# The first projection as seven block products in three passes, and the cross keys' exponentials and copies in halves

### Which function is being tuned?

```
def attn(h):                                  # h = layernorm(x), the first sublayer
    qkv = clip(einsum('bsd,ed->bse', h, Wqkv), -8, 8)      # [16, 128, 3072]
    q, k, v = split(qkv); q, k = layer_norm(q), layer_norm(k)
    ...                                       # causal ALiBi attention, 32 heads of 32
    return einsum('bsd,ed->bse', out, Wout)
def xattn(q, k, v):                           # k = v = ctx_4096, 8 heads of 64
    qh, kh, vh = Wq q, Wk k, Wv v
    qh = softmax(qh, axis=-2) * SCALE
    kh = softmax(kh, axis=-1)
    context = kh vh^T; out = Wo (context^T qh) + bo
    return out / norm(out) * g * sqrt(128)
x = x + attn(layernorm(x)); x = x + xattn(layernorm(x), ctx, ctx); x = x + ffn(layernorm(x))
```

### What does the change do?

`qkv_phase` is rewritten. A pass makes 1024 of the 3072 output columns, and goes through the 16 row tiles in 8 pairs. A pair of tiles (256 rows), the 1024 inputs and the 1024 columns are each cut in two, and the eight block products are made from seven products of sums (each 4 blocks of the contraction by three hi/lo terms: 12 matmuls of 128x512). The sums of the rows are made by GpSimd for every pair, the sums of the weights by VectorE and GpSimd for every pass, and every operand is split in high and low parts, for the rows again in every pass, since the turned rows go to HBM (`xt`) in the first pass and are read back in the others. The chained products share PSUM banks: ScalarE copies ("snaps") the bank between products, and VectorE adds, clips, and the results are stored in 512 KB. The output projection's weights are split, all of them, in the last pair of this stage.

In `attention_phase` the exponential of a cross-key tile, the transposes after it and the copy into `kT` are each done in two halves of 512 columns with a semaphore step for each; the sum of the exponentials becomes the sum of two. The loading and splitting of half of the output weights ahead of the first turn is gone.

```diff
@@ -135,13 +76,11 @@
         enter, run_feed_forward = feed_forward(nc, place, pb, sem, shift, w13, s13, w2, s2, shifts, x2, xt, xd, hid, out)
         constants(nc, sem, ident, half_neg)
+        with ExitStack() as ph:
+            w_hi, w_lo = qkv_phase(nc, place, pb, sem, ph, x, w_attn, qkv, xt, ident, half_neg, ln_stats, ln_moments)
         with ExitStack() as both:
-            w_hi = [sb(f"w_hi{i}", [P, KT, N], F32R, both) for i in range(2)]
-            w_lo = [sb(f"w_lo{i}", [P, KT, N], F32R, both) for i in range(2)]
-            with ExitStack() as ph:
-                qkv_phase(nc, sb, pb, sem, holds, ph, x, w_attn, qkv, ident, half_neg, ln_stats, ln_moments,
-                          w_hi, w_lo)
+            sb("output_projection", [P, 4, KT, N], F32R, both)
             with ExitStack() as ph:
                 finish_rows = attention_phase(nc, sb, pb, sem, holds, ph, x, ctx_kv, w_attn, qkv, x2, xt, q_w, q_b, k_w,
                                               k_b, wqk, wv, wo, bo, g, ident, half_neg, w_hi, w_lo, enter)
...
+def qkv_phase(nc, place, pb, sem, ph, x, w_attn, qkv, xt, ident, half_neg, ln_stats, ln_moments):
+    HK = KT // 2
+    KB = 1024
+    PAIRS = NB // 2
+    PASSES = 3
+    ALL = PASSES * PAIRS
+    r_hi = [place(f"qr_hi{j}", [P, HK, N], F32R, 16 * j * KB) for j in range(7)]
+    r_lo = [place(f"qr_lo{j}", [P, HK, N], F32R, (16 * j + 8) * KB) for j in range(7)]
+    r_raw = [place(f"qr_raw{j}", [P, HK, N], F32, (16 * j + 8) * KB) for j in range(7)]
+    wo_hi = [place(f"qwo_hi{i}", [P, KT, N], F32R, 16 * i * KB) for i in range(2)]
+    wo_lo = [place(f"qwo_lo{i}", [P, KT, N], F32R, (32 + 16 * i) * KB) for i in range(2)]
+    b11, b12, b21, b22, t2 = [place(f"qw{i}", [P, HK, N], F32, (112 + 8 * i) * KB) for i in range(5)]
+    rows = place("qrows", [P, 2, D], F32, 112 * KB)
+    xr = place("qx_raw", [P, 2, KT, P], F32, 152 * KB)
+    sums = place("qsums", [P, 4, N], F32, 160 * KB)
+    l_hi = [place(f"ql_hi{j}", [P, HK, P], F32R, (168 + 4 * j) * KB) for j in range(7)]
+    l_lo = [place(f"ql_lo{j}", [P, HK, P], F32R, (170 + 4 * j) * KB) for j in range(7)]
+    res = place("qres", [P, 5, N], F32, 196 * KB)
+    rows_first = place("qrows_first", [P, 2, D], F32, 196 * KB)
+    turn = [pb(f"qkv_turn{i}", [P, KT, P], ph) for i in range(2)]
+    acc = pb("qkv_acc", [P, 4, N], ph)
+    chain = [acc[:, i, :] for i in range(2)]
+    bank_b, bank_c = acc[:, 2, :], acc[:, 3, :]
...
+    quarter = sums[:, :, :].rearrange("p a (k c) -> p a k c", k=HK)
+    a11, a12 = xr[:, 0, 0:HK, :], xr[:, 0, HK:KT, :]
+    a21, a22 = xr[:, 1, 0:HK, :], xr[:, 1, HK:KT, :]
+    s1, s2, s3, s4 = [quarter[:, i, :, :] for i in range(4)]
+    left = [a11, s1, s2, a12, s3, s4, a22]
+    SUM_OF = {1: 1, 2: 2, 4: 3, 5: 4}
+    right = [b11, r_raw[1], t2, b21, b12, b22, r_raw[6]]
+    R_ORDER = (0, 2, 1, 3, 4, 5, 6)
+    C11, CLIP11, C22, CLIP22, C12, CLIP12, CLIP21 = range(1, 8)
+    U1, V, U2, U3 = range(1, 5)
+    def formed(p, j):
+        return 7 * p + R_ORDER.index(j) + 1
...
-                    sp.wait_ge(w_lo_done, c * PIECES + r - 1)
-                sp.dma_start(stage[:, r % 2, :], w_attn[c, :, r, :]).then_inc(w_in[r % 2], 16)
+            def weights(p, kh, cb, to, name):
+                sp.dma_start(to[:, :, :], w_attn[2 * p + cb, :, HK * kh:HK * kh + HK, :]).then_inc(w_in[name], 16)
...
+            weights(0, 0, 0, b11, "b11")
+            weights(0, 0, 1, b12, "top")
+            weights(0, 1, 1, b22, "top")
+            weights(0, 1, 0, b21, "b21")
+            for it in range(-1, ALL):
+                n, q, p = it + 1, it % PAIRS, it // PAIRS + 1
+                if PAIRS <= n < ALL:
+                    sp.wait_ge(s["l_lo"], 7 * n)
+                    sp.wait_ge(s["summed"], 4 * n)
+                    if n == PAIRS:
+                        sp.wait_ge(s["xt_out"], PAIRS * 16)
+                    at = 2 * (n % PAIRS)
+                    sp.dma_start(xr[:, :, :, :], xt[at:at + 2, :, :, :].rearrange("a p k c -> p a k c")).then_inc(
+                        x_in[0], 16)
+                if it + 2 < PAIRS:
+                    if it < 0:
+                        sp.wait_ge(s["t_done"], 2)
+                        sp.wait_ge(s["r_lo"], formed(0, 0))
+                    for t in (2 * it + 4, 2 * it + 5):
+                        sp.wait_ge(s["turned"], t - 1)
+                        load_rows(t)
+                if n < PAIRS:
+                    sp.wait_ge(s["raw_done"], 2 * n + 2)
+                    sp.dma_start(xt[2 * n:2 * n + 2, :, :, :].rearrange("a p k c -> p a k c"), xr[:, :, :, :]).then_inc(
+                        s["xt_out"], 16)
+                if it >= 0:
+                    if q == 1:
+                        sp.wait_ge(s["r_lo"], 7 * p)
+                        sp.wait_ge(s["t14_done"], 2 * p)
+                        weights(p, 0, 1, b12, "top")
+                    if q == 2:
+                        weights(p, 1, 1, b22, "top")
+                    if q == 3:
+                        weights(p, 1, 0, b21, "b21")
+                    if q == (6 if p == 1 else 4):
+                        sp.wait_ge(s["turned"], NB)
+                        weights(p, 0, 0, b11, "b11")
+                    for i in range(2):
+                        sp.wait_ge(s["combined"], 7 * it + (CLIP12, CLIP21)[i])
+                        sp.dma_start(qkv[2 * q + i, :, (p - 1) * D:p * D].rearrange("p (a n) -> p a n", a=2),
+                                     res[:, 2 * i:2 * i + 2, :]).then_inc(stored[i], 16)
+            for i in range(2):
+                sp.wait_ge(stored[i], ALL * 16)
...
+        def _(pool):
+            def part(p, j, one):
+                weights_ready(pool, p, 2)
+                weights_ready(pool, p, 5 if j == 1 else 3)
+                if p:
+                    pool.wait_ge(s["mm_done"], 7 * (PAIRS * p - 1) + j + 1)
+                nc.gpsimd.tensor_tensor(r_raw[j][:, :, :], one[:, :, :], t2[:, :, :], ALU.subtract).then_inc(
+                    s["t14_done"], 1)
+            def add(n, i, to, one, other, op):
+                if n:
+                    pool.wait_ge(s["l_lo"], 7 * (n - 1) + (2, 3, 5, 6)[i])
+                nc.gpsimd.tensor_tensor(to, one, other, op).then_inc(s["summed"], 1)
+            normalise(0)
+            normalise(1)
+            for it in range(-1, ALL - 1):
+                n = it + 1
+                if (p := first_of(it)) is not None:
+                    part(p, 6, b21)
+                if (p := opens(it)) is not None:
+                    part(p, 1, b22)
+                left_ready(pool, n, 0)
+                add(n, 0, s1, a21, a22, ALU.add)
+                pool.wait_ge(s["summed"], 4 * n + 1)
+                add(n, 1, s2, s1, a11, ALU.subtract)
+                add(n, 2, s3, a11, a21, ALU.subtract)
+                pool.wait_ge(s["summed"], 4 * n + 2)
+                add(n, 3, s4, a12, s2, ALU.subtract)
...
+        def _(act):
...
+            def left_high(n, j):
+                left_ready(act, n, j)
+                if n:
+                    act.wait_ge(s["mm_done"], 7 * (n - 1) + j + 1)
+                nc.scalar.activation(l_hi[j][:, :, :], left[j], ACT.Copy).then_inc(s["l_hi"], 1)
+            def right_high(p, j):
+                if p < PASSES:
+                    weights_ready(act, p, j)
+                    if p:
+                        act.wait_ge(s["mm_done"], 7 * (PAIRS * p - 1) + j + 1)
+                    nc.scalar.activation(r_hi[j][:, :, :], right[j][:, :, :], ACT.Copy).then_inc(s["r_hi"], 1)
+            def output_high(cb):
+                for n in ("b11", "b21", "top"):
+                    act.wait_ge(w_in[n], (PASSES + 1) * (32 if n == "top" else 16))
+                act.wait_ge(s["mm_done"], 7 * (ALL - 1) + 1 + cb)
+                for kh, block_of in enumerate(((b11, b21), (b12, b22))[cb]):
+                    nc.scalar.activation(wo_hi[cb][:, HK * kh:HK * kh + HK, :], block_of[:, :, :], ACT.Copy).then_inc(
+                        s["r_hi"], 1)
+            def snap(it, which, bank, to, product_of):
+                act.wait_ge(s["mm_done"], 7 * it + product_of + 1)
+                if which in (U1, U2):
+                    act.wait_ge(stored[0], 16 * it) if it else None
+                elif which == U3:
+                    act.wait_ge(stored[1], 16 * it) if it else None
+                elif it:
+                    act.wait_ge(s["combined"], 7 * (it - 1) + C22)
+                nc.scalar.activation(to, bank, ACT.Copy).then_inc(s["snapped"], 1)
+            for it in range(-1, ALL):
+                n, run, go_on = it + 1, it >= 0, it + 1 < ALL
+                first, opened = first_of(it), opens(it)
+                if run:
+                    left_high(it, 6)
+                    snap(it, U1, chain[it % 2], res[:, 0, :], 0)
+                if first is not None:
+                    right_high(first, 5)
+                if opened is not None:
+                    if opened < PASSES:
```

(256 more changed lines are left out.)

132 lines of the change are left out of this document (46 added, 86 removed).

### What does the profiler show before the change?

The page is one execution under the profiler, slowest core; times in us unless marked ns, Lnnn a source line. Parts: engine busy times, 40 slices in busy tenths (PEclk is TensorE's granted clock), DMA queues, the critical chain, the costliest instruction groups (busy, mean ns, idle before and its releaser), DMA issues. The chain is left out here.

```text
span 3143.1 us, 40939 instructions
## 1 busy us (share of the span) xinstructions
PE 2955.9 (94%) x14456; PEld 2264.2 (72%) x14456; DVE 1922.4 (61%) x3107; ACT 1251.6 (40%) x2782; POOL 1192.1 (38%) x1031
## 2 busy tenths in 40 slices
PE   7999999699999999999999779999999999799999
PEld 6888888466666666666666558888778888688877
DVE  5411111466666666666666676766766667688887
ACT  2100000455566656666666443333433333233332
POOL 2100000233333333433333334444243333778885
PEclk9999999799999999999999979999999999899999
DMA  4322222211111111111111213333422233633323
GB/s 139 102 71 75 73 72 72 94 39 57 47 47 47 47 47 47 47 59 47 47 47 54 104 44 123 122 126 115 171 91 88 87 114 106 221 100 113 111 80 128
DMA packets 106804, 268.46 MB, mean 85 GB/s; under 512 B 12736, under 2 KB 18880, under 8 KB 104128
## 3 DMA queue, kind: packets, MB, share of 16 engines
q1 hardware_dynamic: 106688, 266.93, 25.7%
HBM read 189.29 MB, written 77.59 MB: 85 GB/s over the span
## 5 line engine op out<-in xcount | busy, mean ns | idle before, releaser
L1875 PE MATMUL ff_room<-xy,ring 128*128 128x512 f32 x1860 | 445.5, 391 | 7.9 <-PEq L929 7.9
L1875 PEld LDWEIGHTS ff_room<-xy,ring 128*128 128x128 f32 x1860 | 350.8, 189 | 81.3 <-issue 8.2
L1875 PE MATMUL ff_room<-xz,ring 128*128 128x512 f32 x1512 | 367.6, 392 | 11.5 <-ACT ends L1592 6.6
L1942 PE MATMUL ff_room<-w_hi,ring 128*128 128x512 f32 x1232 | 341.5, 394 | 22.5 <-DVE acc L1766 17.4
L1875 PEld LDWEIGHTS ff_room<-xz,ring 128*128 128x128 f32 x1512 | 286.3, 190 | 72.7 <-DVE ring L1276 9.4
L294 DVE TENSOR_SCALAR qkv_out<-qkv_acc 128x512 f32<-128x512 f32 x96 | 66.4, 692 | 395.0 <-PE qkv_acc L324 395.0
L1942 PEld LDWEIGHTS ff_room<-w_hi,ring 128*128 128x128 f32 x1232 | 232.7, 190 | 76.5 <-issue 16.8
L1766 DVE TENSOR_TENSOR acc<-ff_room,acc 128x512 f32<-128x512 f32 x336 | 218.8, 683 | 62.1 <-PE ff_room L1942 61.5
L727 ACT ACTIVATE scores<-scores,neg_max 128x128 f32<-128x128 f32 x512 | 199.1, 390 | 122.7 <-DVE neg_max L507 122.7
L775 POOL TENSOR_TENSOR scores<-scores,row_rec 128x512 f32<-128x512 f32 x128 | 133.2, 1040 | 266.7 <-DVE row_rec L847 266.7
L1592 ACT ACTIVATE ends<-ff_room 128x512 f32<-128x512 f32 x126 | 75.3, 598 | 379.1 <-PE ff_room L1875 379.1
(11 more groups left out here) (196 smaller groups left out, 6043.6 us busy)
## 6 DMA issues: line engine op xcount, KB each, us to landing
words<-in_w SPq DMA_DIRECT2D x86, 512.0 KB, 5.2
qkv<-qkv_out SPq DMA_DIRECT2D x96, 256.0 KB, 2.0
hid<-ends SPq DMA_DIRECT2D x88, 256.0 KB, 3.3
hraw<-hid SPq DMA_DIRECT2D x20, 1024.0 KB, 5.7
qk_in<-qkv SPq DMA_DIRECT2D x16, 1024.0 KB, 4.9
w_stage<-in_w_attn SPq DMA_DIRECT2D x56, 256.0 KB, 3.0
words<-in_w SPq DMA_DIRECT2D x88, 128.0 KB, 2.9
sc<-in_s SPq DMA_DIRECT2D x38, 256.0 KB, 4.0
```

The costliest lines, as they stand in the source:

```text
L1875: last = nc.tensor.matmul(out.rearrange("p (a b) -> p a b", a=SETS), l, r, start=not onto and n == 0, stop=n == len(pairs) - 1, skip_group ...
L1942: last = nc.tensor.matmul(bank2(m, j, pair), l, r, start=onto is None and n == 0, stop=n == len(pairs) - 1, skip_group_check=onto is not None)
```

### How fast was the old version?

| | |
|---|---|
| time, median of 3 runs | 3145.02 us (3142.13 to 3146.7) |
| the profiled execution's own time | 3144.97 us |
| its span | 3143.1 us, granted TensorE clock 0.976 of full on average |
| TensorE busy | 2955.9 us (94%), 14456 matmuls |
| VectorE busy | 1922.4 us (61%) |
| ScalarE busy | 1251.6 us (40%) |
| GpSimd busy | 1192.1 us (38%) |
| first matmul of the first projection | 24.18 us |
| last clip of the first projection | 561.70 us |

### Faster or slower?

Run time stayed within half a per cent, down by 0.2%.

The changed kernel took 3,138.67 us (median of 15 runs, 3,133.79 to 3,141.77) where the kernel before, in the same comparison, took 3,145.02 us (3,142.13 to 3,148.42). The ratio is 0.998, with a 95% interval of 0.9973 to 0.9987: faster by 0.2%, 4 to 8.5 us, and not by the 51 us that were forecast.

A forecast was written before the change was run, and what follows sets the result against it. TensorE was taken to bound the kernel where the change acts. Projection 38 us (64 removed, less 12 at the start, 12 at changes of pass, 2 at the end), entry 5 and halves 8 sum to 51: 3,094 us, range 3,074 to 3,114.

The forecast's parts named there:

- 288 matmuls less, counted as 64 us: First projection: 2,016 matmuls instead of 2,304, at 0.223 us each, all on TensorE's path, 64 us removed.
- A pair's work on the other engines fits under 19 us: Projection: a pair takes TensorE 19 us; VectorE's 7 lows and 7 adds and clips about 10 us, others less.
- the strongest counter-argument: Projection: each of 24 pairs waits some 3 us for a snap held by the previous store, 72 us, giving 3,166 us.
- The two changes of pass, 6 us each: Projection: five more 2.4 us VectorE low parts in one pair and a late bank-freeing add; 12 us lost in all.
- The start, first product at 23 us and first pair to 52 us, 12 us lost: Projection's first pair: weight differences precede the first low part, and the second product waits for operands; about 12 us lost.
- The entry into the turns, 5 us: Before the first attention turn: the splitting of weights there goes, saving 5 us.
- The end, 2 us for a store of 512 KB: End of the projection: a 512 KB store costs 2 us.
- The halves, 8 us: Attention turns: halves hide up to 0.5 us of each TensorE wait but add ScalarE fixed costs; 8 us over 16 turns.

### Why was the prediction wrong?

The kernel was forecast at 3,094 us and took 3,138.67.

The main cause: the 65 us of matmuls that the block products removed were nearly all given back in 5 of the 24 pairs of tiles, 26 us in the first pair and 33 in the four around the two changes of pass, where the weights' block sums and their high and low parts are formed anew. With the weights of the second and third pass neither loaded nor formed, and the first pass's used in their place, the kernel took 3,104.16 us, 34.5 less.

The largest part of that which runs isolate, 11 to 17 us of these 59, is that GpSimd's 128x2048 differences (4.6 to 5.0 us each) stop VectorE's operations on SBUF just where TensorE waits for VectorE: a clip that takes 0.43 us took 4.46 beside one such difference. With those six differences moved to VectorE, which gives the bottleneck more work, the kernel took 3,121.8 us, 16.9 less, of which 11.2 came at the changes of pass. With four GpSimd operations added whose results nobody reads, it took 3,149.94 us, 11.3 more. The rest is VectorE's own added work, GpSimd's sums and VectorE's low parts stretching each other, and TensorE running slowly behind its waits; no run divides these.

- **288 matmuls less, counted as 64 us: right.** Away from the start and the changes of pass, seven pairs ran in 133.3 us, 19.04 each, without a gap and at the full clock; 84 matmuls times 0.227 us are that, and 288 of them are 65 us.
- **A pair's work on the other engines fits under 19 us: right.** The stores, which the strongest counter-argument had holding up each of 24 pairs for 3 us, cost no such thing: six pairs of pass 0 had 4.8 us of waits together (the longest 1.79 us), six of pass 1 took 114.5 us, 19.1 each.
- **The two changes of pass, 6 us each: this is the step that failed most.** They cost 18 and 15 us, read against dense pairs. The count took VectorE's five low parts and a late add as if they ran undisturbed beside the others' work, and gave GpSimd's two differences no price for VectorE. The nearest thing measured before, the feed-forward's change of halves with 8.4 us lost, would have given 17 for the two. GpSimd's differences held VectorE for some 4 us each, twice a change of pass, and its sums took 3.3 us for 1.04 beside the low parts. With the differences on VectorE the two changes cost 11.2 us less; the other 22 are not divided by any run. The waits alone were 4.74 + 8.00 us in the first change and 2.27 + 9.56 in the second, 24.6 us. The other 8.6 are matmuls that ran slowly after waits: behind the wait of 8.00 us four took 1.87 us to the next four, where four take 0.91, and the granted clock was 0.83 over that pair. There TensorE ran at about its 1.2 GHz level for some us; the prediction put that at nothing.
- **The start, first product at 23 us and first pair to 52 us, 12 us lost: the mechanism right, its size wrong.** The first product came at 20.02 us, but the pair ended at 67.4 us, 15 us later than forecast. The 12 us were not what the two moments give: 23 to 52 us is 29 for a pair of 21, 8 lost, so the sum had some 4 us too many here, which by luck hid part of the miss. Of the 26 us lost, 11 were slow matmuls (granted clock 0.82), again put at nothing. Moving the differences off GpSimd gave 5.8 us back; part of that can be the difference itself, 4.93 us on GpSimd for 2.3 on VectorE, as ScalarE waited for it. In the trace a low part of 128x2048 took 5.20 us for 2.29 and GpSimd's first two sums 3.30 and 3.19 us for 1.04, so more of it looks like the same conflict, but no run took the sums away; how the remaining 9 of the 15 us divide is open.
- **The entry into the turns, 5 us for the splitting of weights that is gone: the amount came, half of it from elsewhere, and that is luck.** The first residual followed the projection's last clip 4.9 us sooner than before. But with the halves alone and that splitting still in place it followed 2.4 us sooner (642.86 after 561.92 us, for 645.04 after 561.70), so the splitting was worth some 2.5.
- **The end, 2 us for a store of 512 KB: about 4, and of another kind.** TensorE was done at 554.7 us and the last clip came at 558.56, behind the split of the output weights (4.49 us) in VectorE's queue.
- **The halves, 8 us: too much, and the mechanism failed.** It was to hide half a us of each of TensorE's waits. Alone, the halves took 3,142.85 us, ratio 0.9992 (0.9982 to 1.0001), and the trace gives 3.8 us by the last residual. But the waits did not get less: a wait that got shorter came back at the next buffer. Over 900 us (12 turns; the prediction said 13) the wait for the exponentials fell from 26.2 to 24.4 us, while the waits for the copies and for VectorE's subtraction rose from 12.0 to 20.0. Two halves of the exponential take ScalarE 1.36 us (0.68 each) for the whole's 1.11. From the first to the last residual TensorE was idle 4.4 us more and busy 5.9 us less for the same instructions, its granted clock 0.99 instead of 0.98. That shorter single waits (at most 1.7 us for 2.1) are the reason for the faster matmuls is likely, but not shown.

The sum, put right for the projection: 65 us removed, 4 for the earlier first product (20.02 against 24.18 us), 2 for slow first matmuls that the old kernel had too; less 26 at the first pair, 33 at the changes of pass, 5 in the other pairs and 4 at the end, leave 3, which is what it gained. With 4.9 at the entry and 2.7 in the turns, and 2.6 lost again in the feed-forward of that execution, that is the 8.1 us between the two spans. Why the feed-forward was longer was not tried; its code is the same.

### What carries over to other kernels?

Before work on GpSimd is counted as free beside VectorE, look whether both read SBUF at the same moment: what one holds, the other waits out, and an operation of 4.6 us on the engine that is idle can cost the busy one more than the 2.3 us of doing it itself. Before a wait is cut in two, look for what the engine waits for next: the sum of its waits may stay. Price the exceptional steps of a new schedule (first tile, change of weights) by adding the durations of both engines there, not by each engine's load, and add the slow matmuls behind each wait of several us. A saving of 65 us in steady state was nearly all returned in 5 of 24 steps.

### What did the runs show of the hardware?

- VectorE's clips, adds and low parts that read and write only SBUF stood still beside a GpSimd difference of 128x2048 until that one had ended, even a clip of 0.43 us (4.46, 4.04 and 3.71 us in three places), but an add with one operand in PSUM that lay inside such a difference (392.11 us in 391.60 to 396.58) kept its 0.68 us. It goes the other way too: GpSimd's 128x512 sums took 3.3 us for 1.04 beside VectorE's 2.29 us low parts, which took 3.4 us there. The longest of those low parts, at 374.78 us beside a difference, took 6.70.
- Behind the weight difference stood two more GpSimd operations in a row, and VectorE got one operation through after each: three of them took 5.05, 4.08 and 3.71 us for 0.68, 0.68 and 0.43.
- A GpSimd difference of 128x2048 took 4.56 to 5.01 us, VectorE's 2.28 to 2.29.
- After a wait of 8.0 us TensorE's next eight matmuls came at 0.45 us each instead of 0.23 (its 1.2 GHz level), after 9.56 us the same; less than 6 us later it was back at 0.23. After a wait of 2.27 us it was at 0.23 from the fifth matmul on.
